# Transformer with experts on one core: router turns and placing moved within the second layer's iterations, start-up fills, weight loads and weight splits rearranged

### What is the reference?

```python
h = layernorm(patches @ W.T + b) * gamma + beta                    # embed
x = layernorm(h)
for i in range(2):                                                 # two layers
    xn = layer_norm(x, ln1_scale[i], ln1_bias[i])
    q, k, v = xpos(xn @ Wq[i]), xpos_down(xn @ Wk[i]), xn @ Wv[i]  # 8 heads of 32
    y = group_norm((q @ k.T * decay) @ v, gn_scale[i], gn_bias[i])
    tmp = xn @ Wg[i]
    x = (tmp * sigmoid(tmp) * y) @ Wo[i] + x
    x = gelu(layer_norm(x, ln2_scale[i], ln2_bias[i]) @ ffn_w1[i]) @ ffn_w2[i] + x
h = h + x
xf = layernorm(layernorm(h)) * ln_gamma + ln_beta                  # experts
probs = softmax(xf @ router_w.T);  top 2 of 8
for e in range(8):
    gate, up = split((xf * dense_gate[:, e]) @ gate_up_w[e].T)
    out += (silu(gate) * up) @ down_w[e].T
return h + layernorm(h) + out
```

### Which lines change?

It has two parts.

- Second layer. TensorE turns xf after the output projection and the first feed-forward product, and makes the logits after the second. ScalarE's list follows that order. VectorE makes the factors of xf (the end of "finish") between its two sine products, and GpSimd makes the root that they need between its two pairs of cosine products. "place" moves from the end of an iteration to the start of the next. The banks are dealt out anew.
- Way in. VectorE clears the PSUM banks first and then fills only parts of tiles. All six pieces of the first layer's weights are issued at once by ScalarE after the first patches are in, each into a staging tile of its own (tiles that are not in use yet). ScalarE makes the high halves, and GpSimd the low halves but for one that VectorE makes. The many DMAs (one for each tile) that pad the spare rows become one, in iteration -1 and not in iteration 2. Pieces of the second layer are loaded and split as before.

The tiles xf and resid_xfT become one tile, and so do x_mid0 and x_mid1, and gate0, gate1 and yT, so that six staging areas fit.

```diff
--- before.py
+++ after.py
@@ -37,14 +37,14 @@
...
-          "finish": (3, BLOCKS, ITEMS), "route": (3, BLOCKS, ITEMS), "scatter": (4, BLOCKS, ITEMS)}
+          "finish": (3, BLOCKS, ITEMS), "route": (3, BLOCKS, ITEMS), "place": (4, BLOCKS, ITEMS), "scatter": (4, BLOCKS, ITEMS)}
...
@@ -151,13 +151,13 @@
...
     for c in range(DC):
         yield "attend", ("g", c)
-    for c in range(DC):
-        yield "route", ("xfT", c)
     for j in range(3):
         yield "mix", ("wo", j)
     yield "feed", ("ffn1", 0)
+    for c in range(DC):
+        yield "route", ("xfT", c)
+    yield "feed", ("ffn1", 1)
     yield "route", ("logits", 0)
-    yield "feed", ("ffn1", 1)
     for r in range(4):
...
@@ -174,8 +174,8 @@
...
-BANKS = {"q": (0, 1), "k": (2, 3), "embed": (4, 5, 6), "yT": (0, 1), "xn2T": (2, 3), "v": (7, 4), "g": (5, 6), "xfT": (0, 1), "wo": (7, 4, 2),
-         "logits": (3,), "scores": (4, 5, 6, 7), "y": (0, 1), "ffn1": (0, 1, 2, 3, 4, 5, 6, 7), "ffn2": (2, 3, 6), "xnT": (4, 5), "prefix": (7,)}
+BANKS = {"q": (1, 3), "k": (0, 2), "embed": (4, 5, 6), "yT": (1, 3), "xn2T": (0, 2), "v": (4, 7), "g": (5, 6), "wo": (7, 4, 2), "xfT": (1, 3),
+         "logits": (0,), "scores": (4, 5, 6, 7), "y": (0, 2), "ffn1": (0, 2, 1, 3, 4, 5, 6, 7), "ffn2": (1, 3, 6), "xnT": (4, 5), "prefix": (7,)}
...
@@ -294,6 +296,11 @@
...
+        staged = {q: resid_xf[:, q * RAW:(q + 1) * RAW] for q in range(3)}
+        staged[3] = hid_whole[:].rearrange("p f t -> p (f t)")[:, 0:RAW]
+        staged[4] = gates_yT[:].rearrange("p k c t -> p (k c t)")[:, DC * BLOCK:DC * BLOCK + RAW]
+        staged[5] = x_mid_both[:, :, 0:2].rearrange("p k j d -> p k (j d)")
...
@@ -455,43 +474,31 @@
...
+            sp.dma_start(w_tok[:], w_tok_d).then_inc(first_in, 16)
             sp.dma_start(patches[:], x_d[0]).then_inc(patches_in.sem, 16)
-            for dst, src in [(w_tok, w_tok_d), (tm, tm_d[:, 0:3])]:
-                sp.dma_start(dst[:], src).then_inc(first_in, 16)
+            sp.dma_start(tm[:], tm_d[:, 0:3]).then_inc(first_in, 16)
             for dst, src in [(fm, fm_d), (ident, sq_d[:, 2]), (sq_m, sq_d[:, 0:2]), (w_rt, w_rt_d), (rope, rope_d), (decay, decay_d), (small, small_d), (ln_rows, tm_d[:, 3:5])]:
                 sp.dma_start(dst[:], src).then_inc(consts_in, 16)
...
-            sp.wait_ge(cleared, CLEARED)
-            load_pieces(0)
-            sp.dma_start(w_o[:], w_att_d[:, :, 4]).then_inc(w_o_in, 16)
-
             def pad():
...
-                for t in range(SPARE):
-                    r0 = EXPERTS * REGION + t * P
-                    sp.dma_start(rows_d[r0:r0 + P, :], padding[:]).then_inc(spare_zero, 16)
+                spare = rows_d[EXPERTS * REGION:SLOTS].rearrange("(t p) d -> p t d", p=P)
+                sp.dma_start(spare, padding[:].unsqueeze(1).broadcast_to([P, SPARE, ROW])).then_inc(spare_zero, 16)
...
-                for l in range(LAYERS):
-                    if it.n == BLOCKS * l - 3:
-                        load_pieces(6 * l)
-                    if it.n == BLOCKS * l:
-                        load_pieces(6 * l + 2)
-                    if it.n == BLOCKS * l + 2:
-                        load_pieces(6 * l + 4)
-                if it.n == 2:
-                    pad()
+                for q, late in ((6, -3), (8, 0), (10, 2)):
+                    if it.n == BLOCKS + late:
+                        load_pieces(q)
 
...
@@ -545,12 +552,14 @@
...
+                if it.n == -1:
+                    pad()
...
@@ -578,12 +587,13 @@
...
+                if it.n == 0:
+                    for k in range(2):
+                        pe.wait_ge(early_split[k], 1)
...
@@ -681,10 +691,6 @@
...
-                if it.has("route"):
-                    w.next(xf_ready)
-                    for c in range(DC):
-                        turn(("xfT", c), xf[it.parity("route")], tiles)
                 if it.has("mix"):
                     l = it.layer("mix")
...
@@ -694,13 +700,17 @@
                 if it.has("feed"):
                     ffn1(0)
                 if it.has("route"):
+                    w.next(xf_ready)
+                    for c in range(DC):
+                        turn(("xfT", c), xf[it.parity("route")], tiles)
+                if it.has("feed"):
+                    ffn1(1)
+                if it.has("route"):
                     left(w, ("xfT", DC - 1))
                     bk, done = start(("logits", 0))
                     for j in range(3):
                         last = product(bk[:, j * EXPERTS:(j + 1) * EXPERTS], [(xfT[:, c, j * P:(j + 1) * P], w_rt[:, c]) for c in range(DC)])
                     last.then_inc(done, 1)
-                if it.has("feed"):
-                    ffn1(1)
...
@@ -846,9 +855,27 @@
...
+            act.wait_ge(first_in, 16 * 2)
+            act.wait_ge(patches_in.sem, 16)
+            for q in range(6):
+                _, src, dst = early_piece(q)
+                act.dma_start(dst, src).then_inc(early_in[q], 16)
+                if q == 1:
+                    act.dma_start(w_o[:], w_att_d[:, :, 4]).then_inc(w_o_in, 16)
+
+            def early_hi_part(q):
+
+                (hi, _), _, src = early_piece(q)
+                act.wait_ge(early_in[q], 16)
+                if q == 1:
+                    act.wait_ge(weights_centred, 3)
+                act.activation(hi, src, ACT.Copy).then_inc(early_hi, 1)
+
             def iteration(it):
                 w = Waits(act, it)
                 if it.n == -1:
+                    for q in range(4):
+                        early_hi_part(q)
                     act.wait_ge(scaled, 5)
...
@@ -904,9 +933,27 @@
...
+                def gelu(f):
+                    if it.has("feed"):
...
+                if it.n == 0:
+                    for q in range(4, 6):
+                        early_hi_part(q)
+                gelu(0)
                 if it.has("route"):
                     for c in range(DC):
                         leave(("xfT", c), xfT[:, c, 0:BLOCK], ACT.Identity, scale=fm[:, 6, 0, c:c + 1], bias=fm[:, 6, 1, c:c + 1])
+                gelu(1)
...
@@ -915,22 +962,8 @@
@@ -915,22 +962,8 @@
                     for j, m in enumerate(ROWS):
                         last = act.activation(resid[0:m, j], hb[0:m, j], ACT.Identity, scale=grown[0:m, j:j + 1], bias=sunk[0:m, j:j + 1])
                     last.then_inc(resid_ready.sem, 1)
...
-                for f in range(4):
-                    gelu(f)
+                gelu(2)
+                gelu(3)
...
@@ -1018,13 +1051,15 @@
...
-            fills = [(t, 0.0) for t in [padding, *x_in, *x_mid, hb, xf_both, xn, xn2, resid_xfT, either[:].bitcast(F32), so_far[:].bitcast(F32), xnT[:].bitcast(F32), *mv.values()]]
-            fills += [(minus_half, -0.5), (euler, float(np.e)), (eps[0], LN_EPS), (eps[1], LAYER_EPS)]
-            for t, value in fills:
-                dve.memset(t[:], value).then_inc(cleared, 1)
             for b in range(8):
                 dve.memset(ps[:, b, :], 0.0).then_inc(cleared, 1)
                 dve.sem_inc(emptied[b], 1)
+            gaps = xnT[:].bitcast(F32).rearrange("p k c (q t) -> p (k c q) t", t=HALF)[:, :, SEQ:HALF]
+            fills = [(t, 0.0) for t in [padding[:], *(t[96:P, 2] for t in (*x_mid, hb)), either[:].bitcast(F32), so_far[:].bitcast(F32), gaps,
+                                        *(t[:] for t in mv.values())]]
+            fills += [(minus_half[:], -0.5), (euler[:], float(np.e)), (eps[0][:], LN_EPS), (eps[1][:], LAYER_EPS)]
+            for t, value in fills:
+                dve.memset(t, value).then_inc(cleared, 1)
...
@@ -1191,27 +1226,46 @@
...
+                if it.n == BLOCKS:
+                    dve.memset(xfT[:, :, BLOCK:3 * P], 0.0).then_inc(xfT_padded, 1)
+                    dve.wait_ge(xfT_padded, 1)
                 if it.has("finish"):
 
                     w.next(h_back)
                     link("finish", dve.tensor_tensor(hb[:], hb[:], x_mid[it.parity("finish")][:], ALU.add))
                     measure("finish", hb, "finish1", stats["finish1"])
-                for l in range(LAYERS):
-                    if it.n == BLOCKS * l + 2:
-                        split_weights(6 * l + 4)
-                        split_weights(6 * l + 5)
-                if it.has("attend"):
-                    for a in range(2):
+                if it.has("place"):
+                    place(it, w, link)
+                if it.n == BLOCKS + 2:
+                    split_weights(10)
+                    split_weights(11)
+                def sine_product(a):
+
+                    if it.has("attend"):
                         w.next(qk_swapped[a])
                         sine = rope[:, a * 2 + 1].unsqueeze(1).broadcast_to([P, 16, SEQ])
                         both = swapped_qk[:, 2 * a:2 * a + 2].rearrange("p c (q t) -> p (c q) t", t=SEQ)
                         dve.tensor_tensor(both, both, sine, ALU.mult).then_inc(sinned_ready.sem, 1)
+
+                sine_product(0)
+                if it.has("finish"):
```

(128 more changed lines are left out.)

34 lines of the change are left out of this document (17 added, 17 removed).

### What did one profiled run look like?

How to read it: one execution, slowest core, us unless ns; L and a number is a source line. 1 busy time by engine, 2 the same in 40 slices (tenths; PEclk the granted TensorE clock), 3 DMA queues, 4 the chain that set the end, 5 groups by cost and what they waited for, 6 DMA issues and landing times.

```text
span 2049.7 us, 52661 instructions
## 1 busy us (share of the span) xinstructions
PE 1799.9 (88%) x18280; PEld 1649.7 (80%) x18281; DVE 1185.3 (58%) x3308; ACT 883.9 (43%) x1847; POOL 938.3 (46%) x996
## 2 busy tenths in 40 slices
PE   4789999999999998999889898978149999999997
PEld 3679999898989888888878888868138888888885
DVE  5776666576656656656656666654454444554442
ACT  1344554455545545655555565544312222222221
POOL 1444543454345335566676666645433333333333
PEclk8889999999999999999999999988579999999998
DMA  3122111121121111111212111211623333333332
GB/s 139 61 83 70 67 46 46 68 68 47 46 81 45 52 59 46 60 60 65 68 54 68 62 64 59 68 34 58 279 53 51 51 52 50 52 52 52 52 52 32
DMA packets 85551, 131.69 MB, mean 64 GB/s; under 512 B 10752, under 2 KB 67584, under 8 KB 84352
## 3 DMA queue, kind: packets, MB, share of 16 engines
q1 hardware_dynamic: 63680, 89.80, 13.7%
q0 software_dynamic: 19392, 26.69, 7.7%
q10 hardware_dynamic: 2304, 12.58, 1.5%
HBM read 58.93 MB, written 45.98 MB: 51 GB/s over the span
## 4 chain that ended last, share of the span: by engine, by line
PE 68%; issue 7%; POOL 7%; DVE 7%; ACT 6%; DMA 3%; SPq 1%; POOLq 0%; ACTq 0%; DVEq 0%
PE ps L617 28%; PE ps L786 14%; PE ps L806 8%; PE ps L602 8%; PE ps L731 3%; POOL qkr L1505 3%; DMA swapped_qk<-qk 3%; PE ps L794 2%; PE ps L712 2%; PE ps L625 2%; ACT hid_whole L856 2%; POOL xn2T L1481 2%; ACT xn L891 1%; ACT hid L861 1%; PE ps L773 1%
## 5 line engine op out<-in xcount | busy, mean ns | idle before, releaser
L786 PE MATMUL ps<-w_gu,e_inT 128*128 x1200 | 317.2, 413 | 2.1 <-ACT e_inT L977 2.1
L617 PE MATMUL ps<-w_f,hid 128*128 128x256 f32 (+1 forms) x2304 | 293.8, 284 | 10.1 <-ACT hid L861 10.1
L617 PE MATMUL ps<-xn2T,w_f 128*128 128x368 f32 x1536 | 296.4, 345 | 0.1
L617 PEld LDWEIGHTS ps<-w_f,hid 128*128 128x128 f32 (+1 forms) x2304 | 281.0, 184 | 15.8 <-ACT hid L861 15.8
L786 PEld LDWEIGHTS ps<-w_gu,e_inT 128*128 128x128 f32 x1200 | 226.9, 189 | 54.0 <-issue 2.9
L617 PEld LDWEIGHTS ps<-xn2T,w_f 128*128 128x128 f32 x1536 | 263.8, 192 | 5.5 <-ACT resid_xfT L856 0.5
L617 PE MATMUL ps<-xnT,w_att 128*128 128x368 f32 x1152 | 224.7, 350 | 30.6 <-issue 16.6
L1098 DVE TENSOR_TENSOR hid<-hid_whole,hid 128x368 fp32r<-128x368 f32 x256 | 136.7, 538 | 172.6 <-ACT hid_whole L856 172.3
L617 PEld LDWEIGHTS ps<-xnT,w_att 128*128 128x128 f32 x1152 | 209.3, 199 | 33.3 <-issue 20.1
L1405 DVE SCALAR_TENSOR_TENSOR e_hid<-ps,e_gate,e_act 128x512 f32<-128x512 f32 x100 | 75.1, 751 | 239.0 <-PE ps L786 239.0
L1548 POOL DMA_INDIRECT out<-e_out,index x100 | 156.5, 1565 | 120.9 <-ACT e_out L988 88.8
(11 more groups left out here) (185 smaller groups left out, 3209.9 us busy)
## 6 DMA issues: line engine op xcount, KB each, us to landing
swapped_qk<-qk SPq DMA_DIRECT2D x128, 184.0 KB, 2.2
e_in<-expert_rows SPq DMA_DIRECT2D x100, 132.5 KB, 2.1
patches<-in_x SPq DMA_DIRECT2D x16, 736.0 KB, 4.2
w_gu<-in_w_gu ACTq DMA_DIRECT2D x8, 1024.0 KB, 15.0
embedded<-hb SPq DMA_DIRECT2D x16, 256.0 KB, 2.2
between_layers<-x_mid SPq DMA_DIRECT2D x16, 256.0 KB, 2.2
x_in<-between_layers SPq DMA_DIRECT2D x16, 256.0 KB, 2.9
hb<-embedded SPq DMA_DIRECT2D x16, 256.0 KB, 3.1
```

Of the source, the lines that this page charges most:

```text
L617: last = pe.matmul(out, a, b, start=k == c == 0, stop=k == 2 and c == n - 1)
L786: last = pe.matmul(ps[:, 1 + 2 * n + u, :], e_inT[u][:, x, c], w_gu[:, z, bass.ds(e, 1), c, n * EFF:(n + 1) * EFF].rearrange("p a n -> p ( ...
```

### What were the times without the change?

| | |
|---|---|
| median of 3 runs | 2040.64 us (2035.76 to 2055.34) |
| profiled execution | 2051.54 us, span 2049.7 us |
| TensorE busy (matmul) | 1799.9 us, 88% of the span |
| VectorE busy | 1185.3 us, 58% |
| GpSimd busy | 938.3 us, 46% |
| ScalarE busy | 883.9 us, 43% |
| mean granted TensorE clock | 0.941 of full speed |
| chain that ended last | TensorE 68%, issue 7%, GpSimd 7%, VectorE 7%, ScalarE 6%, DMA 3% |

### Did it help?

New time over old: 0.9726, so faster.

The changed kernel takes 1988.19 us (median of 4 runs, 1983.75 to 1995.43) against 2044.4 us for the kernel before in the same comparison (4 runs): a ratio of 0.9726, 95% interval 0.9666 to 0.9786, so about 56 us less. The profiled execution took 1991.53 us with a span of 1989.7 us, 60.0 us under the span before.

The account below looks back on a forecast made before the run. TensorE was taken to bound the kernel in both layers, so the gain is its idle time removed: second layer 56 less 8, so 48 us, plus way in 17 us, total 65 us, giving 1976 us, range 1955 to 2003.

Parts of the forecast that it names:

- the output projection and the first feed-forward product cover the wait for xf: Second layer, TensorE: these products, 4.45 and 1.36 us, run ahead of the turn and cover its 3.83 us wait.
- the earlier factors: Second layer: factors of xf also made earlier, so nearly all the wait for xf goes; no size of its own.
- The second layer's size: Second layer: a gain of 56 us, less 8 us that comes back, so 48 us.
- The 13 waits: TensorE before the turn of xf: 3.4 us in each of 13 iterations with attention and route, 45 us.
- the clock: Second layer: matmuls behind each wait run at a better granted clock; 5 us allowed.
- 8 were taken off: Second layer: later residual rows, x_in and logits give some of the gain back, 8 us.
- the residual rows and GpSimd's power: Residual rows leave ScalarE later, delaying x_in; later logits push GpSimd's power and scatter towards the next iteration; within the 8 us.
- The last iterations: Last three iterations, with less work left on TensorE: a gain of 6 us.
- The way in: Start and first layer's weight loading: a gain of 17 us in all.
- the start: Way in: first loads bound the start, about 8 us earlier, and the weight split leaves VectorE; about 10 us together.
- the way to item 2: Way in: split of w_f and SyncE's loads and padding before the swap of q and k go; 9 us.
- the 2 us set aside for GpSimd's halves: Way in: GpSimd's slow low halves may give back 2 us of the gain.

### Why the prediction of 1976 us was right in its time and wrong in its mechanism

The forecast was a time of 1976 us (1955 to 2003), 65 us less. The kernel took 1988.19 us, 56 us less. Direction and range held. The main cause of the gain is not the one that the sum led with.

**Main cause.** VectorE and GpSimd now make the factors of xf earlier, between the two sine and the two cosine products. That alone takes the wait for xf from TensorE: 42.3 us in the 13 second-layer iterations that hold both attention and route. With these factors early and TensorE's old order kept, the 13 iterations took 503.1 us, with no wait for xf. With both parts of the reordering undone they took 566.0 us, as in the kernel before (566.1 us). The changed kernel took 526.2 us for them. The rebuilt way in, alone with the new banks and the moved place stage, left the kernel at a ratio of 0.9925 (0.9895 to 0.9954). The full change is at 0.9726 (0.9666 to 0.9786).

**The step that failed: that the output projection and the first feed-forward product cover the wait for xf.** The prediction set the covering work (4.45 and 1.36 us) against a wait of 3.83 us and did not ask what that work itself waits for. It named the earlier factors only as a second reason. The output projection writes into banks that hold v. ScalarE moves v out after it has normalised xf, in list order, so TensorE cannot start the projection while ScalarE waits for xf's factors. With the turn late and the factors late, the wait stood before the output projection, 52.1 us in 13 iterations, and the kernel took 2060.04 us, 1.0081 of the time before. With ScalarE told to move v out ahead of xf, and nothing else changed, that wait was gone (1999.0 us, 532.8 us for the 13 iterations against 590.2). So the cover can work, but it is not what this change gained by.

In the changed kernel the late turn, with the logits, ScalarE's list and the logits' bank that go with it, cost 23.1 us of the 13 iterations: the kernel with the turn first and the factors early took 503.1 us for them, and the whole of it was at a ratio of 0.9627 (0.9566 to 0.9687). Of the 23.1 us about 10 are idle time, for the turned xf ahead of the logits (5.6 us), for v (4.9 us) and for the hidden halves (7.4 and not 4.2 us), less what fell before the product with v. The other 12.8 us are the same 6344 matmuls running longer (497.0 against 484.3 us), at a granted clock of 0.97 and not 0.98. That the small new waits bring the clock down is argued from this, not shown.

**The second layer's size.** The forecast was 56 us less 8 us, so 48, the last iterations included. Measured were 39.9 us in the 13 iterations and 8.5 us after them, 48.4. That these agree is luck: the early factors gave about 63 us and the late turn, which was to give the gain, took about 23 back. The terms differ too. The 13 waits held 42.3 us, where 45 were forecast. TensorE's busy time fell by 8.8 us (505.8 us became 497.0), where 5 were allowed for the clock. About 11 us came back as other idle time, where 8 were taken off; the residual rows and GpSimd's power, named for that, do not appear among the waits.

**The last iterations.** The 6 us were expected from the turn; 8.5 were measured. The late turn did shorten TensorE's waits for xf there, from 9.0, 8.9 and 14.9 us to none, 1.0 and 14.6. With both halves undone they were 8.0, 7.8 and 14.7. But a new wait of 5.5 us, for GpSimd's product of the gates with y, came ahead of the output projection, and the end hardly gained: from the scores of item 31, the last of the 32 items, to the end the kernel with both halves undone took 692.6 us, against 699.5 before and 691.1 in the changed kernel. So 7.0 of the 8.5 us are there without the reordering, and come from what is left of the change in that part, such as the moved place stage and the banks. The chain of the kernel before shows VectorE placing rows for 1.2 us (1436.98 to 1438.17 us) between the last feed-forward sum and the sum with the embedded rows. In the changed kernel the second sum follows at once (1379.69, 1379.71 us). Three iterations of that make 3.6 us at most. The rest was not taken apart.

**The way in.** 17 us were forecast, 10 for the start and 9 for the way to item 2, less 2. Measured were 3.9 us up to the scores of item 0, the first block of the first layer, and 6.4 us from there to those of item 2, so 10.3. Four more kernels with the same way in were profiled: their scores of item 0 came 3.7 to 4.6 us earlier than before the change, and the way from there to item 2 took 8.3 to 9.9 us less. So the 9 us are within what these executions show, and the mis-sized term is the start. The first matmul came 6.8 us earlier, but the first projection only 2.8 us. Of the difference 1.0 us is the embedding itself (8.26 and not 7.31 us), which was not taken apart. The rest is work that VectorE and GpSimd now do side by side. VectorE's three products took 3.24 us beside a GpSimd subtraction of 1024 columns, and 1.28 us in the run in which GpSimd made no low halves. A product over 3 columns took 2.29 us against 0.16. In that run the first projection began at 32.04 us and not 36.65, and 4.1 of these 4.6 us lie behind the embedding. So the 2 us set aside for GpSimd's halves should have been about 4. Page "SBUF — State Buffer" of the Trainium skill, section "SBUF: two separate sides", says that the port pair that GpSimd and VectorE share is an exclusive lock, held for the whole instruction by whichever starts first, also against a VectorE instruction with two SBUF inputs, as this product is; the 2.29 us for 3 columns, beside a GpSimd instruction of 2.34 us that began first, agree with it.

### What carries over to other kernels?

When independent work is moved ahead of a wait to cover it, follow what that work itself needs, down to the banks it writes and the list of the engine that empties them: here the cover stood behind the very wait, and the kernel with the cover and without the early factors took 2060.04 us, 1.0081 of the time before. Try a change of two halves in all four combinations; here one half gave about 63 us and the other cost about 23, while the forecast had credited the second. When work is taken off VectorE and given to GpSimd in a stretch where VectorE is on the path, count the VectorE instructions that will stand beside it, small ones too.

### What did the runs show of the hardware that was not expected?

- Small VectorE instructions can be held up for the whole of a GpSimd one. A VectorE product over 3 columns took 2.29 us beside a GpSimd subtraction over 1024 columns, and 0.16 us without it; three `tensor_scalar` over 256 columns took 3.16 us and 1.05.
- Waits of TensorE came with longer matmuls behind them. Against the kernel with early factors and the turn first, the kernel with both halves undone left TensorE idle for 38.6 us more in the 13 iterations, and the same 6344 matmuls took 24.3 us more (508.6 against 484.3 us); the kernel with late factors and the late turn was idle for 54.6 us more, and the matmuls took 32.5 us more (516.8 us). The output projection's matmuls took 381 ns on average with early factors and the turn first, 387 ns in the changed kernel, 515 ns with both halves undone (waits of about 3 us ahead of the turn before them) and 533 ns where 4 us of waiting stood right ahead of them. The granted clock of the stretch was 0.98, 0.97, 0.95 and 0.93. Page "TensorE: Matmul & The Clock Gate" of the Trainium skill, part 1, says that the clock has two levels, 1.2 and 2.4 GHz, and that idleness brings the lower one; the longer matmuls behind the waits agree with it.
